# Start-up interleaving, a store gate, the order of gating and the output stores of a sequence-mixing and expert kernel

## The diff under test

The change does five things. The input of tile 0 is loaded by one transfer instead of four, and its `emit_prep1` and `emit_chain1` come ahead of the `so` chain instead of among and behind it. The compute engines wait for the small weights `wrt_b` at the start. The stores of tile 3 no longer wait for the second half of `At_sb` (`at2`). In the second part tile 0 loses its own order of the first four groups, and the work on the next tile is emitted one group earlier in every tile. Each half tile of y is stored by one transfer after its last block, instead of four.

```diff
     def uld_full(s):
-        return 64 * (s + 1)
+        return 16 if s == 0 else 16 + 64 * s
 
     def uld_q(s, b):
-        return 64 * s + 16 * (b // 8 + 1)
+        return 16 if s == 0 else 16 + 64 * (s - 1) + 16 * (b // 8 + 1)
...
     def so(eng, fn):
...
         P.op(eng, fn, inc="seq")
-        SO_CTR[0] += 1
-        if SO_CTR[0] % 5 == 0 and SO_CTR[0] <= 45 and PRE0:
-            PRE0.pop(0)()
...
-    for eng in ("vector", "scalar", "tensor"):
-        P.wait(eng, "ld0", P.count("ld0"))
-    for eng in ("sync", "gpsimd"):
+    for eng in ("vector", "scalar", "tensor", "sync", "gpsimd"):
         P.wait(eng, "ld0", P.count("ld0"))
         P.wait(eng, "ldg", P.count("ldg"))
-    LDG_ALL = P.count("ldg")
-
-    for q in range(4):
-        P.dma("sync", lambda e, q=q: e.dma_start(
-            out=UB[0].ap()[:, q * 4096:(q + 1) * 4096],
-            in_=bass.AP(u_in, q * 4096, [[16384, 128], [1, 4096]])), "uld")
+
+    P.dma("sync", lambda e: e.dma_start(out=UB[0].ap()[:, :], in_=u_in.ap()[0]), "uld")
     _steps0, _b1, _b2 = emit_prep1(0)
-    PRE0.extend(_steps0)
+    for _st in _steps0:
+        _st()
+    emit_chain1(0, _b1, _b2)
+
+    P.wait("tensor", "sx", rb_cnt[0])
...
-    while PRE0:
-        PRE0.pop(0)()
-    emit_chain1(0, _b1, _b2)
...
                 P.wait("scalar", "v_xe", vxe_b + 8 * (q + 1))
-                if s == 3 and q >= 2:
-                    P.wait("scalar", "at2", 16 * 16)
                 P.dma("scalar", lambda e, s=s, buf=buf, q=q: e.dma_start(
...
                 P.wait("gpsimd", "v_xe", vxe_b + 8 * (q + 1))
-                if s == 3 and q >= 2:
-                    P.wait("gpsimd", "at2", 16 * 16)
                 P.dma("gpsimd", lambda e, s=s, buf=buf, q=q: e.dma_start(
...
-        kr_start = 0
-        if s == 0:
-            kr_start = 4
-            for kr in range(4):
-                if kr == 3:
-                    P.wait("tensor", "gq", gq_done[0])
...
-            for _ in range(8):
-                if nxt_steps:
-                    nxt_steps.pop(0)()
-
-        for kr in range(kr_start, 8):
+        for kr in range(8):
...
             if s + 1 < NS1:
-                if kr <= 3:
+                if kr <= 2:
                     for _ in range(2):
                         if nxt_steps:
                             nxt_steps.pop(0)()
-                elif kr == 4:
+                elif kr == 3:
                     while nxt_steps:
                         nxt_steps.pop(0)()
                     emit_scores(s + 1)
-                elif kr == 5:
-                    if s == 0:
-                        P.wait("tensor", "v_ht", 4)
+                elif kr == 4:
                     sx_r2 = emit_chain2(s + 1, nb2)
                     emit_score_fix(s + 1, sx_r2)
                     emit_gating_pre(s + 1)
-                elif kr == 6:
+                elif kr == 5:
                     emit_gating_chain(s + 1, 0)
                     emit_gating_chain(s + 1, 1)
-                elif kr == 7:
+                elif kr == 6:
                     emit_gating_chain(s + 1, 2)
                     emit_gating_chain(s + 1, 3)
                     emit_gating_post(s + 1)
...
         if s2 >= 2:
-            P.wait("sync", "yd", 64 * (s2 - 1))
+            P.wait("sync", "yd", 16 * (s2 - 1))
...
-        for q in range(4):
-            dstap = bass.AP(y_out, s1 * 128 * (NBLK * F1) + g * 8192 + q * 2048,
-                            [[NBLK * F1, 128], [1, 2048]])
-            P.wait("scalar", "v_y", 16 * s2 + 4 * (q + 1))
-            P.dma("scalar", lambda e, dstap=dstap, xf=xf, q=q: e.dma_start(
-                out=dstap, in_=xf.ap()[:, q * 2048:(q + 1) * 2048]), "yd")
+        dstap = bass.AP(y_out, s1 * 128 * (NBLK * F1) + g * 8192, [[NBLK * F1, 128], [1, 8192]])
+        P.wait("scalar", "v_y")
+        P.dma("scalar", lambda e, dstap=dstap, xf=xf: e.dma_start(out=dstap, in_=xf.ap()[:, :]), "yd")
```

More of the change, by code:

```diff
@@ L318, in gd @@
         P.dma("gpsimd", fn, "sqg")
-    PRE0 = []
-    SO_CTR = [0]
     def so(eng, fn):
@@ L917, in emit_gating_post @@
                 psA.ap()[:, 1792 + 128 * q:1920 + 128 * q][0:64, :]))
-    P.wait("tensor", "ldg", LDG_ALL)
     P.wait("tensor", "sx")
@@ L1030, in build_nc @@
             gps = psA.ap()[:, 1024:1536] if gslot == 0 else psS.ap()[:, :]
-            if s == 0 and kr == 4:
-                P.wait("tensor", "v_ht", 3)
             P.wait("tensor", "gq", gq_done[s])
@@ L1121, in build_nc @@
                 2.0, xf.ap()[:, dd * 512:(dd + 1) * 512], ALU.mult, ALU.add), inc="v_y")
-        for q in range(4):
-            dstap = bass.AP(y_out, s1 * 128 * (NBLK * F1) + g * 8192 + q * 2048,
-                            [[NBLK * F1, 128], [1, 2048]])
-            P.wait("scalar", "v_y", 16 * s2 + 4 * (q + 1))
-            P.dma("scalar", lambda e, dstap=dstap, xf=xf, q=q: e.dma_start(
-                out=dstap, in_=xf.ap()[:, q * 2048:(q + 1) * 2048]), "yd")
-    P.wait("scalar", "yd", 64 * NS3)
-    P.wait("sync", "yd", 64 * NS3)
+        dstap = bass.AP(y_out, s1 * 128 * (NBLK * F1) + g * 8192, [[NBLK * F1, 128], [1, 8192]])
+        P.wait("scalar", "v_y")
+        P.dma("scalar", lambda e, dstap=dstap, xf=xf: e.dma_start(out=dstap, in_=xf.ap()[:, :]), "yd")
+    P.wait("scalar", "yd", 16 * NS3)
+    P.wait("sync", "yd", 16 * NS3)
     with nc.Block() as blk:
```

## The computation

```python
# u: (2, 8192, 4096), i.e. 16384 tokens of 4096
x = u + s4(layernorm(u))                     # K from Lambda, p, q, B, Ct, step
# s4(v) = irfft(rfft(v, 8192) * rfft(K, 8192))[..., :4096] + D * v
v = layernorm(x)
scores = v @ Wr.T                            # (tokens, 64)
top_vals, top_idx = top_k(scores, 16)
G = scatter(softmax(top_vals), top_idx)      # (tokens, 64)
h = einsum('nd,krd->nkr', v, A)              # 64 experts of rank 16
y = x + 2 * einsum('nkr,kdr->nd', h * G[:, :, None], B)
```

## The kernel as it stood

| what | before |
|---|---|
| median of 2 runs | 1442.8 us |
| the profiled execution's own time | 1440.44 us |
| its span on the slowest core | 1438.9 us |
| spans of the 8 cores | 1424.6 to 1438.9 us |
| TensorE matmul, busy | 975.6 us (68%) |
| VectorE, busy | 455.9 us (32%) |
| ScalarE, busy | 193.7 us (13%) |
| GpSimd, busy | 178.8 us (12%) |
| mean granted TensorE clock, over the cores | 0.801 to 0.812 |
| read from and written to HBM | 119.15 and 83.89 MB |

### Profiler output for the unedited kernel

The page is one execution under the profiler, slowest core; times in us unless marked ns, Lnnn a source line. Parts: engine busy times, 40 slices in busy tenths (PEclk is TensorE's granted clock), DMA queues, the critical chain, the costliest instruction groups (busy, mean ns, idle before and its releaser), DMA issues.

```text
span 1438.9 us, 13271 instructions; the slowest of 8 cores (1424.6 to 1438.9 us)
## 1 busy us (share of the span) xinstructions
PE 975.6 (68%) x3767; PEld 393.0 (27%) x3837; DVE 455.9 (32%) x954; ACT 193.7 (13%) x402; POOL 178.8 (12%) x221
## 2 busy tenths in 40 slices
PE   1655347568667668346298758767876943999998
PEld 0133132112112112112132323322332411444443
DVE  2022126248238339312404132222212001433343
ACT  1300013342342342000100010010001000000000
POOL 6700000440440445000000000000000000000000
PEclk9855557779879879768696778977878976999999
DMA  6300005955747327998100020020005057689996
GB/s 118 141 0 1 7 1 201 289 183 179 260 146 226 97 88 180 184 241 234 68 0 1 1 117 1 0 85 33 0 1 102 15 123 224 219 289 284 309 308 231
DMA packets 28977, 186.60 MB, mean 130 GB/s; under 512 B 7976, under 2 KB 8745, under 8 KB 12906
## 3 DMA queue, kind: packets, MB, share of 16 engines
q1 hardware_dynamic: 9274, 84.52, 17.3%
q0 software_dynamic: 12720, 34.11, 13.7%
q10 hardware_dynamic: 6912, 67.11, 12.5%
HBM read 119.15 MB, written 83.89 MB: 141 GB/s over the span
## 4 chain that ended last, share of the span: by engine, by line
PE 49%; DMA 14%; DVE 12%; issue 10%; POOL 6%; another core or an unknown queue 4%; ACT 4%; DVEq 1%; ACTq 0%; POOLq 0%; SPq 0%
PE psA L1112 15%; PE psA L1020 13%; DMA xsp_b<-U 7%; POOL sqs L272 3%; DMA Bt_hi<-bt_in 3%; PE ps L827 3%; PE psA L984 2%; PE psX L874 2%; DVE sqs L821 2%; DMA U<-u_in 2%; DVE cvt L727 2%; PE psA L711 1%; PE ps L277 1%; POOL wrt_b L369 1%
## 5 line engine op out<-in xcount | busy, mean ns | idle before, releaser
L1020 PE MATMUL psA<-X,At_sb 128*128 128x512 bf16 x876 | 217.6, 408 | 1.7 <-issue 1.1
L1112 PE MATMUL psA<-htl_b,Bt_hi 128*128 128x512 bf16 x502 | 132.3, 383 | 41.3 <-DMA Bt_hi<-bt_in 40.8
L1119 DVE SCALAR_TENSOR_TENSOR XF<-psA,XF 128x512 f32<-128x512 f32 x128 | 88.5, 692 | 176.7 <-PE psA L1112 104.6
L272 POOL TENSOR_TENSOR sqs<-ubf 128x512 bf16<-128x512 bf16 x128 | 131.0, 1054 | 45.7 <-PE ps L277 30.8
L1112 PE MATMUL psA<-htl_a,Bt_lo 128*128 128x512 bf16 x501 | 131.6, 383 | 0.7 <-issue 0.2
L1020 PEld LDWEIGHTS psA<-X,At_sb 128*128 128x128 bf16 x896 | 92.1, 104 | 121.2 <-issue 32.9
L264 PE MATMUL ps<-ubf,sumw 128*128 128x512 bf16 x127 | 60.8, 479 | 75.0 <-ACT ubf L259 73.7
L732 DVE TENSOR_TENSOR U<-U,cvt 128x512 f32<-128x512 f32 x128 | 89.9, 702 | 13.7 <-DVE cvt L727 0.5
L259 ACT CAST ubf<-U 128x512 bf16<-128x512 f32 x128 | 72.9, 615 | 156.5 <-PE ps L264 47.3
L711 PE MATMUL psA<-ln1w,cm_T 128*128 128x512 bf16 x309 | 91.8, 392 | 0.7 <-issue 0.5
L727 DVE TENSOR_TENSOR cvt<-psA,Rb 128x512 f32<-128x512 f32 x128 | 87.7, 685 | 7.0 <-PE psA L717 6.9
(11 more groups left out here) (236 smaller groups left out, 700.0 us busy)
## 6 DMA issues: line engine op xcount, KB each, us to landing
U<-u_in SPq DMA_DIRECT2D x16, 2048.0 KB, 9.0
xsp_f<-U ACTq DMA_DIRECT2D x16, 2048.0 KB, 11.8
XF<-xsp_f SPq DMA_DIRECT2D x32, 1024.0 KB, 6.8
y_out<-XF ACTq DMA_DIRECT2D x32, 1024.0 KB, 6.7
xsp_b<-U POOLq DMA_DIRECT2D x16, 1024.0 KB, 12.9
X<-xsp_b SPq DMA_DIRECT2D x3, 4096.0 KB, 13.6
At_sb<-at_in POOLq DMA_DIRECT2D x32, 256.0 KB, 39.3
X<-xsp_b SPq DMA_DIRECT2D x2, 2048.0 KB, 14.5
```

Of the source, the lines that this page charges most:

```text
L272: P.op("gpsimd", lambda e, b=b, q=q, w=w: e.tensor_mul(sqs.ap()[:, q * 512:(q + 1) * 512], UBF.ap()[:, w * 512:(w + 1) * 512], UBF.ap()[:, ...
L1020: P.op("tensor", lambda e, kr=kr, db=db, pb=pb, xb=xb: e.matmul(psA.ap()[:, pb * 512:(pb + 1) * 512], At_sb.ap()[:, db * 1024 + kr * 128:d ...
L1112: P.op("tensor", lambda e, d=d, kbo=kbo, kb=kb, pb=pb, s1=s1, bt=bt: e.matmul(psA.ap()[:, pb * 512:(pb + 1) * 512], bt.ap()[:, kbo * DM + ...
L1119: P.op("vector", lambda e, dd=dd, pb=pb, xf=xf: e.scalar_tensor_tensor(xf.ap()[:, dd * 512:(dd + 1) * 512], psA.ap()[:, pb * 512:(pb + 1) ...
```

## Measured

New time over old: 1.0513, so slower.

| what | before | after |
|---|---|---|
| median | 1443.96 us (10 runs, with those of this comparison) | 1521.67 us (11 runs) |
| ratio of after to before | | 1.0513, 95% interval 1.0476 to 1.0551 |
| the profiled execution's own time | 1440.44 us | 1517.33 us |
| its span on the slowest core | 1438.9 us | 1515.8 us |
| spans of the 8 cores | 1424.6 to 1438.9 us | 1501.5 to 1515.8 us |

The change makes the kernel 5.1% slower. By the ratio that is 1443.96 x 0.0513 = 74 us (69 to 80). The medians are of all executions, the ratio of the undisturbed ones alone. The mean granted clock is the same, so the time was not lost there. The busy time of TensorE differs mainly because 70 more of its matmuls were recorded after.

A forecast was written before the change was run, and what follows sets the result against it. The prediction took the kernel as a chain of four parts with different limits, the change acting at a seam of each; 30 + 2 + 5 + 11 + 10 = +58 us gave 1501 us, between 1482 and 1519.

The forecast's parts named there:

- the start: Setup: square sums end later behind one 8 MB load, VectorE work is exposed; +38.5 - 8.5 = +30 us.
- the second part: Down projection: tile 0 loses its own order, +5 us; X loads wait 5.5 us twice behind first groups, +11.
- the last part: Output stores: one 4 MB store replaces four; longer tail +7 us, loads coming later behind it +3.
- The seam: Tile 3 stores beside weights: 44 us of TensorE idleness go, but DMA engines are saturated; 0 to +5, taken +2 us.

## Afterwards

### Why the prediction was nearly right, and which terms were off

The forecast was 1501 us, between 1482 and 1519, and slower with a chance of 0.92. The ratio puts the kernel at 1443.96 x 1.0513 = 1518 us (1512.7 to 1523.5), at the upper edge; the plain median of its runs is 1521.7. Direction and places were right, the sum of +58 was 16 us short of +74. That it came so close is in part luck: +6 too many in the second part made up for some of the 26 us that the other terms lacked.

**The main cause of the measured outcome is the start.** It was forecast at +30 us and is +35, nearly half of the whole (first operation of the first part at 256.9 us instead of 222.0, medians over the cores). With the new start alone the kernel took 1.0277 of the time before, and the setup 255.7 us. It has two halves of nearly the same size. With the new order but the input still in four loads, the setup took 238.5 us: 16.5 us are the order, which puts 13 us of small VectorE operations (92.4 to 105.3 us in after) behind the sums instead of under the load. The other 17.2 us are the single 8 MB load: it lands faster in all (28.0 us, against 34.7 for the four quarters, which the forecast put at 36), but GpSimd's 32 squares at 1.0 us each cannot start before it has landed. They end at 83.5 us instead of 64.9. The forecast had this right (83). Its 5 us too few are small sizes: the first small matmul moved by 40.1 us (65.35 to 105.46) and not 38.5; moving the LayerNorm row from the end gave back 7.2 us and not 8.5 (from the last load of `Xt` to the transfer of `c1row`, 48.7 us before and 41.5 after); and the four small loads of `Xt` in the chain took 1.7 us more in all.

**The step that failed is the last part.** The sum had "its tail ... +7, and loads come later behind it, +3". The tail is +7.1 (13.4 us behind the last matmul instead of 6.3), but the stalls are +18.2, not +3. With the single 4 MB store alone the last part took 286.1 us instead of 266.6, so it comes from the store and from no other part of the change. The step took the four loads of a half tile as merely starting later, and left out what a store does to a load beside it. The four 1 MB loads are a chain, each issued when the one before has landed. Beside 1 MB stores each took a median of 6.7 us on the slowest core, so four take 27, just under the 27.7 us that TensorE needs for a half tile. A load issued up to 10 us behind a 4 MB store landed only when the store did, 11 to 18 us after its own issue (86 of 86 such loads, over the 8 cores of after and of the kernel with the store alone); the other three took 5 to 8. The chain then takes a median of 32 us a half tile (30.0 to 35.2), and VectorE, then TensorE, wait for it.

The later release of the buffer, which the forecast named, is not enough for it: with the large store kept and the four loads in flight together the last part fell to 266.6 us and the kernel to 1.0032 of the time before, though the buffer still came free 7 us later than before (13.4 us after the last block instead of 6.4, medians; 16.7 in after). And in after the release was there before the chain of loads was ready for it, in 38 of 40 cases. With the loads in flight together they were done about when the next store began (overlap at most 3 us), so that run shows that the chain beside the store is the cause, and not that loads in flight together would fare better beside a store.

Why a load waits for the store is not shown. The Trainium skill (DMA: Bandwidth & Descriptors, section Queues, rings and completion order) says that a DMA engine takes turns between the queues that have work, and drains a whole packet of one before it turns to the next. The trace fits turns that get long with a large store: loads issued 0.3 to 6 us ahead of one took 4.7 to 9.8 us, loads issued behind it landed with it. It counts 144 pieces for each store whatever its size (33.55 MB in 1152 after, 33.56 MB in 4608 before), so each piece of the large one holds four times as much; whether these are the packets that the page means, it does not tell, and no run here changed them alone.

**The second part was over-estimated**: +16 (5 for tile 0 without its own order, and twice 5.5 for a late load of an X tile) against +9.8. The X load of the tile after next did come on the path, twice (892 and 1025 us in after), as forecast, but at 5.5 us a time it was priced too high: on the slowest core VectorE waited 7.0 us for both together, where the loads took 13.2 and 12.2 us and the first group ahead of them 9.0 each. From tile start to tile start, medians over the cores, tile 1 took 131.5 us instead of 129.4 and tile 2 132.7 instead of 129.1. Tile 0, forecast at +5, was +6.5 (130.7 instead of 124.2). With the new order alone the kernel took 1.0075 of the time before, +11 us.

**The seam was under-estimated**, where the stores of tile 3 no longer wait for the weights: +2 against +7.4 in the medians (+4 to +7, since the kernels with an unchanged seam scatter by 3.5 us). That TensorE's idleness of 44 us would be worth nothing was right: with those waits taken out alone the kernel was not faster but 0.7% slower (1.0067, 1.0035 to 1.0100). The two stores of 2 MB that no longer wait run beside the weights: the wait behind the weights was 72.3 us instead of 60.2 (slowest cores of the two runs), and the transfers behind it gave back only 6.9 of these 12.1 us. The assumption that only the same bytes count failed: what is needed first now shares the DMA engines with what is needed last.

The four single parts add up to 40 + 25 + 11 + 10 = 86 us against 74 together. The difference is within what the intervals allow (the start's alone is 16 us wide).

### What to carry to other kernels

Whether a large transfer beats small ones is decided by what runs beside and behind it: the 8 MB load landed sooner than its four pieces and still cost 17 us, because the work on the first piece could not start, and the 4 MB store took 15.5 us where four pieces take 6.7 each, and still cost 27 us: 8 because all of it stands behind the last block, and 19 because it held up a chain of small loads that had 1 us of slack a round. Before enlarging a transfer, look for chains of transfers with one in flight, and compare their round with the round of the engine that they feed; here putting four in flight removed the whole stall, because they were done before the next store began. And an idle TensorE is worth nothing while a saturated transfer queue sets the end: a wait that holds back stores nobody needs can be what lets the needed load through first.

### What the runs showed of the hardware that was not expected

- A 1 MB load took a median of 6.7 us beside 1 MB stores and about 5 to 6 us beside none. Issued up to 10 us behind a 4 MB store it landed 0.2 to 1.5 us after that store, 11 to 18 us after its issue, in 86 of 86 cases; issued 0.3 to 6 us ahead of one it took 4.7 to 9.8 us.
- The 4 MB store took a median of 16.7 us with such a chain of loads beside it and 13.4 us with none (15.5 and 12.0 on the slowest cores).
- Some cores of kernels with the small stores lost time in the last part: 277.5 us on the slowest core with the store gates alone removed, 274.6 with the new start and four input loads, against 264.0 to 270.3 on the cores of before. The loads' median does not explain it by itself: it was 7.8 us on both, but also 7.7 and 7.8 on two cores of before that took 266.7 and 270.3 us. The cause was not found.
- The DMA engines' share of busy time in the last part fell (from 9s to 6s and 7s of tenths) while the loads became the bound: here a chain of single transfers limited the kernel without filling the engines.
